# Spectral layer: transforms of 256 over 16 residues instead of 128 over 32, filters applied on the four row quarters of TensorE

## The chip, the cores and the metric

The program runs on all 8 cores of one Trainium2 chip. Each core handles a quarter of the output rows of one of the two batch entries, and computes the spectral layer of its batch entry in full. The metric is the device time in microseconds of the slowest core; lower is better.

## The reference

The model is a chain of layers over x of shape (2, 64, 64, 128): a selective-scan block, an exponential-average gate, linear attention, the spectral layer, additive attention and a mixture of experts. The change touches the spectral layer. With u the layer-normed input (4096 positions, 128 channels) and phi a table of 4096 x 16 filter taps:

```python
U_plus  = irfft(Vf[None, :, :, None] * rfft(u)[:, :, None, :])[:, :sl]
U_minus = irfft(Vf[None, :, :, None] * rfft(u * sgn)[:, :, None, :])[:, :sl] * sgn
out = einsum('btkd,k,kde->bte', U_plus, s, Mpp) + einsum('btkd,k,kde->bte', U_minus, s, Mpm)
out = out + compute_ar_u(Mu, u)      # three taps, 128x128 each
```

So every channel is convolved causally with 16 filters, over even and over odd lags, and the 2 x 16 results are mixed by 128x128 matrices (`m_plus`, `m_minus`) and summed.

## The kernel before

Layout is channels by positions, 128 x 4096 (`xt`). A position is written as block j times 2 RB plus a residue r and a parity. `spectral_ffn` (L1725) first normalizes, turns each residue's row to have j on partitions (`turn`), and transforms along j with a real DFT of length 2 NW (`expand`, L1860), storing the spectra to DRAM (`x_rows`). Before the change NW = 64 frequencies (transforms of 128) and RB = 32 residues. The filters' spectra (`phi_table`) were made once in `opening` (L229) and lie in DRAM.

The main loop runs over the frequencies. At each frequency the convolution over j is a product, and what is left is a small convolution over residues with real and imaginary parts: a matmul with 2 RB = 64 contracted rows. Even lags (`kind` 0) take rows 0 to 63 and odd lags (`kind` 1) rows 64 to 127. A value in float32 is split in two parts (`hi` by rounding to fp32r, `lo` the rest), and each product is made of three matmuls: hi by hi, hi by lo, lo by hi.

`convolve(c)` (L1948) is one of 256 steps: 3 pairs of matmuls, 64 rows by 512 columns (8 filters x 64), one of each pair on each half of the rows, into two PSUM banks `ps_z`. ScalarE rounds each bank to `z_hi` (`round_z`, L2007), VectorE makes `z_lo` from the bank and `z_hi` (L2039). `mix(m)` (L1968 to L1970) is 12 matmuls of 128 rows by 256 columns, which apply the matrices of two filters to four steps' results and add into `ps_o`; it runs MIX_LAG = 5 steps behind. Eight steps make a `duo` (two frequencies, even and odd outputs, two halves of the filters), and `copy_out` (L2015) moves a duo's output to `o_all`.

The order on each engine is the order in which the code is written. PE: convolve(c), mix(c - 5). ScalarE: round_z(c), with `round_phi` (L1996) on every second step, `round_x` (L1987) and `copy_out` once in eight. GpSimd: `phi_lo` (L2055) and `x_lo` (L2048). The SP queue fetches two frequencies' filters and spectra once their buffers were split. After the loop each residue's row is turned back (L2082), transformed back (`invert`, L2092) and added to `xt` (L2114).

## Time and profile before

| | us |
|---|---|
| three runs | 3254.97, 3260.34, 3380.32 (median 3260.34) |
| the profiled execution | 3250.34, span of its slowest core 3248.6 |
| main loop of the spectral layer in that span | 2207.2 to 2854.4 |

The page gives each engine's busy share over the whole span. The spectral layer is one of some ten stages that follow each other, so a share over the span says little about it; the stage is read by windows of the trace, and the order of its instructions by the timeline. In the timeline a row is a group of like instructions, with its start and the time to its last end; starts of neighbours, not durations, tell the pace, since matmuls are pipelined.

### The profile page before, as it was taken

The numbers are of one execution on the slowest core, as the hardware profiler recorded it, in microseconds if no ns is written. First come the engines' busy times: TensorE is split into PE (matmuls) and PEld (weight loads), VectorE is DVE, ScalarE is ACT, GpSimd is POOL, SyncE is SP. The second block draws the span as 40 slices with busy tenths as digits, with TensorE's granted clock in tenths as the row PEclk, the third lists the DMA queues.
The fourth block names the chain that finished last, engine by engine and source line by source line (L and its number), as shares of the span: only waits on it lengthen the run. The fifth ranks groups of instructions, "written<-read, shape, count | busy, mean of one in ns | idle before, by whom it ended". The sixth has DMA issues, their size and how long they took to land. (4 is left out here: it accounts for less than half of the span.)

```text
span 3248.6 us, 39650 instructions; the slowest of 8 cores (3233.9 to 3248.6 us)
## 1 busy us (share of the span) xinstructions
PE 2510.3 (77%) x12303; PEld 1243.7 (38%) x12303; DVE 2498.7 (77%) x2827; ACT 2315.5 (71%) x4294; POOL 1944.2 (60%) x873
## 2 busy tenths in 40 slices
PE   7567677776767677778677767779999999987776
PEld 3222222222222222222222223436777777753233
DVE  6779899899999999989999966745555555558883
ACT  2277878787878788878888753656666666659993
POOL 3279999999999999999999860003333333300001
PEclk9877888888888888787888779989999999989998
DMA  5153535353535344534353410033222222100000
GB/s 187 43 127 89 125 86 130 83 134 83 131 86 126 91 118 99 120 97 119 98 120 97 111 56 11 1 96 80 66 66 66 66 66 66 33 13 1 1 1 7
DMA packets 127858, 259.32 MB, mean 80 GB/s; under 512 B 22600, under 2 KB 48728, under 8 KB 126112
## 3 DMA queue, kind: packets, MB, share of 16 engines
q1 hardware_dynamic: 127648, 256.80, 32.0%
q8 instruction: 98, 1.61, 0.2%
q14 instruction: 112, 0.92, 0.1%
HBM read 111.42 MB, written 11.08 MB: 38 GB/s over the span
## 5 line engine op out<-in xcount | busy, mean ns | idle before, releaser
L1061 POOL TENSOR_TENSOR h<-h,c_rep 128x1024 f32<-128x1024 f32 x512 | 1198.8, 2366 | 102.1 <-ACT state L899 101.9
L1031 DVE TENSOR_TENSOR_SCAN h<-da_sb,state,ps_inflow 128x512 f32<-128x512 f32 x448 | 546.3, 1259 | 55.2 <-ACT da_sb L940 27.8
L737 PE MATMUL ps_y<-h,common_sb 128*32 128x512 f32 x2048 | 581.9, 753 | 8.6 <-POOL h L1061 8.6
L1031 DVE TENSOR_TENSOR_SCAN h<-ps_da,state,h 128x512 f32<-128x512 f32 x448 | 547.2, 1263 | 48.5 <-issue 34.2
L720 PE MATMUL ps_inflow<-common_sb,ub_tok 128*128 128x128 f32 x2048 | 379.0, 328 | 262.0 <-DVE h L1031 261.2
L2039 DVE TENSOR_TENSOR z_lo<-s_ps_z,z_hi 128x512 fp32r<-128x512 f32 x512 | 329.6, 686 | 315.2 <-ACT z_hi L2007 309.8
L644 POOL TENSOR_TENSOR h<-xt,b_rep 128x1024 f32<-128x1024 f32 x160 | 462.1, 2888 | 71.4 <-DMA xt<-poly 65.7
L720 PEld LDWEIGHTS ps_inflow<-common_sb,ub_tok 128*128 128x128 f32 x2048 | 267.9, 165 | 571.7 <-DVE h L1031 315.3
L888 ACT ACTIVATE ub_tok<-u_rows,b_tok 128x256 f32<-128x256 f32 x1024 | 452.1, 497 | 3.9 <-ACT u_rows L850 0.4
L2007 ACT ACTIVATE z_hi<-s_ps_z 128x512 fp32r<-128x512 f32 x512 | 278.1, 598 | 219.2 <-PE s_ps_o L1970 177.6
L2055 POOL TENSOR_TENSOR phi_lo<-phi_in,phi_hi 128x512 fp32r<-128x512 f32 x128 | 197.7, 1545 | 273.7 <-ACT phi_hi L1996 273.7
L940 ACT ACTIVATE da_sb<-d_rep,neg_a 128x512 f32<-128x512 f32 x512 | 338.6, 710 | 0.0
L899 ACT ACTIVATE state<-h 128x2 f32<-128x2 f32 x512 | 102.5, 200 | 321.6 <-DVE h L1031 320.0
L940 ACT ACTIVATE ps_da<-d_rep,neg_a 128x512 f32<-128x512 f32 x512 | 330.7, 680 | 0.0
L1968 PE MATMUL s_ps_o<-z_hi,m_hi 128*128 128x256 f32 x1024 | 314.3, 307 | 0.7 <-DVE z_lo L2039 0.7
L1970 PE MATMUL s_ps_o<-z_hi,m_lo 128*128 128x256 f32 x1024 | 289.9, 283 | 0.0
L1969 PE MATMUL s_ps_o<-z_lo,m_hi 128*128 128x256 f32 x1024 | 289.6, 283 | 0.0
L2048 POOL TENSOR_TENSOR x_lo<-x_in,x_hi 128x512 fp32r<-128x512 f32 x32 | 41.0, 1282 | 394.0 <-ACT x_hi L1987 394.0
L2608 POOL TENSOR_TENSOR gpart<-glate 128x256 f32<-128x256 f32 x8 | 5.8, 726 | 397.1 <-ACT glate L2563 396.5
L2257 ACT ACTIVATE th<-th 128x4096 f32<-128x4096 f32 (+3 forms) x80 | 236.0, 3027 | 7.7 <-DVE th L2312 7.7
L1968 PEld LDWEIGHTS s_ps_o<-z_hi,m_hi 128*128 128x128 f32 x1024 | 195.3, 191 | 91.8 <-issue 90.6
L2312 DVE TENSOR_SCALAR th<-g_rep,f_bias 128x1024 f32<-128x1024 f32 (+7 forms) x320 | 188.5, 655 | 41.2 <-PE ps_s L2291 40.6
(356 smaller groups left out, 4102.9 us busy)
## 6 DMA issues: line engine op xcount, KB each, us to landing
d_rep<-delta SPq DMA_DIRECT2D x512, 128.0 KB, 3.1
xt<-poly SPq DMA_DIRECT2D x512, 128.0 KB, 3.0
c_rep<-staged_bc SPq DMA_DIRECT2D x128, 256.0 KB
phi_in<-phi_table SPq DMA_DIRECT2D x128, 256.0 KB, 4.0
b_rep<-staged_bc SPq DMA_DIRECT2D x64, 256.0 KB
x_in<-x_rows SPq DMA_DIRECT2D x128, 64.0 KB, 3.0
xt<-in_x_cm_dram SPq DMA_DIRECT2D x8, 512.0 KB, 6.5
m_plus<-in_m_plus_dram SPq DMA_DIRECT2D x4, 1024.0 KB, 5.8
```

The lines of the kernel that those rows point to most:

```text
L644: return eng.tensor_tensor(h[x % HR][:, :, :], u_rep[:, q], halves(b_rep[:, hf, :], 2), ALU.mult)
L720: mm = pe.transpose(ps_r[f][:, i * P:(i + 1) * P], ub[hf][:, i, f * QUADS + q, :], identity)
L737: pe.matmul(ps_y[part * DB:(part + 1) * DB, f, :], cm("sum4"), h[x % HR][:, f, :], start=False, stop=(n >= PAIRS - KINDS * QUADS + KINDS * ...
L888: ins = act.activation(ub[hf][:, i, :, part * DB:(part + 1) * DB], u_tok[:, i, :].rearrange("p (g c) -> p g c", c=DB), ACT.Copy, scale=b_t ...
L940: act.activation(da[v % RING][:, :], d_rep[:, q, f, :], ACT.Exp, scale=neg_a[:, t // CB, f, n:n + 1]).then_inc(da_ready, 1)
L1031: dve.tensor_tensor_scan(h[x % HR][:, f, order], da[v % RING][:, order], inflow, start, ALU.mult, ALU.add).then_inc(scanned, 1)
L1061: pool.tensor_tensor(h[x % HR][:, :, :], h[x % HR][:, :, :], halves(c_rep[:, g, :], 2), ALU.mult).then_inc(hc_ready, 1)
L1968: pe.matmul(out, hi, z, start=(kh == 0 and k == 0 and kind == 0), stop=False)
L1969: pe.matmul(out, hi, rest, start=False, stop=False)
L1970: mm = pe.matmul(out, lo, z, start=False, stop=(kh == 1 and k == KH - 1 and kind == 1))
L2007: act.activation(z_hi[unit % 2][:, kind, :, c % 4, :].bitcast(R32), ps_z[c % 3][kind][:, :].rearrange("p (k r) -> p k r", k=KH), ACT.Copy) ...
L2039: dve.tensor_tensor(z_lo[unit % 2][:, kind, :, c % 4, :].bitcast(R32), ps_z[c % 3][kind][:, :].rearrange("p (k r) -> p k r", k=KH), z_hi[u ...
```

## The change

NW becomes 128 and RB 16. The contraction over residues has 2 RB = 32 rows, so that four products fit on TensorE's rows: even and odd lags, each for even and for odd outputs (`tile` 0 to 3, before a step each for even and odd outputs). The filters' rows are loaded twice, for either output. There are 128 steps; in each, two frequencies (`w`) x 3 products x 4 tiles = 24 matmuls of 32 rows by 256 columns, into four of six rotating PSUM banks. `mix(m)` covers four filters and has 24 matmuls; MIX_LAG is 2. Every second `round_phi` moves from ScalarE to GpSimd as a copy. The filters of four frequencies are fetched at once, in runs of 1 KB instead of 2 KB in DRAM. `expand` uses all 128 rows for each of the two parts of the spectrum, the inverse is a sum of two matmuls of 128 columns, and its scaling moved from `opening` into the spectral layer. The constants `dft` grow from 416 KB to 896 KB; they are loaded in `opening` and with the gate's statistics.

```diff
-    S4, K, AR, ALLM, RB, NW = 4, 16, 3, 16 * P, 32, 64
+    S4, K, AR, ALLM, RB, NW = 4, 16, 3, 16 * P, 16, 128
...
-    DUO = NW // 2
+    FOURS = NW // 4
...
+        def fetch(eng, four):
 
             for kind in range(2):
-                run = table[kind, 4 * w:4 * w + 1, K:K + RB * K]
-                eng.dma_start(phi_in[w % 4][2 * RB * kind:2 * RB * (kind + 1), :, :].rearrange("p (f r) k -> p f (r k)", f=2),
-                              bass.AP(tensor=run.tensor, offset=run.offset,
-                                      ap=[[K, RB], [2 * TB, 2], [TB, 2], [1, RB * K]])).then_inc(phi_loaded[w % 4], 16)
-
...
-                            return
-                        for h in range(2):
+                        rows, some = (P, 4) if m < NM - 1 else (NW - 1, 1)
+                        turns = ft("forward" if m < NM - 1 else "late")
+                        for f in range(2):
                             if m:
-                                pe.wait_ge(x_copied, 2 * m + h - 1)
-                            pe.matmul(ps_x[h][:, :, :], ft("forward")[NW * h:NW * (h + 1), :], tok[m % 2][NW * h:NW * (h + 1), :, :],
+                                pe.wait_ge(x_copied, 2 * m + f - 1)
+                            pe.matmul(ps_x[f][:, 0:some, :], turns[0:rows, NW * f:NW * (f + 1)], tok[m % 2][0:rows, 0:some, :],
                                       start=True, stop=True).then_inc(x_mul, 1)
...
-            ps_z = [[p2.ps(f"s_ps_z{s}{kind}", [P, CH]) for kind in range(2)] for s in range(3)]
+            ps_z = [p2.ps(f"s_ps_z{s}", [P, CH]) for s in range(ZB)]
-            MIX_LAG = 5
+            MIX_LAG = 2
...
+            def columns_of(some, c, tile):
+
+                kind, j = divmod(tile, 2)
+                return some[c // 2 % 2][:, kind, :, :, :].rearrange("p k (w j) r -> p j w k r", j=2)[:, j, 2 * (c % 2):2 * (c % 2) + 2]
+
+            def bank(c, tile):
+                return ps_z[(4 * c + tile) % ZB][:, :].rearrange("p (w k r) -> p w k r", w=2, k=KH)
...
+                    for four in range(2, FOURS):
+                        sp.wait_ge(phi_split, 4 * (four - 1))
+                        fetch(sp, four)
+                        sp.wait_ge(x_split, four - 1)
+                        fetch_x(sp, four)
...
 
-                        duo, v = c // 8, c // 2
-                        w, j = v % 2, c % 2
-                        pe.wait_ge(x_split, duo + 1)
-                        pe.wait_ge(phi_split, v + 1)
-                        if c >= 3:
-                            pe.wait_ge(z_split, 2 * (c - 3) + 2)
-                        for left, right, start, stop in ((x_hi, phi_hi, True, False), (x_hi, phi_lo, False, False),
-                                                         (x_lo, phi_hi, False, True)):
-                            for kind in range(2):
-                                rows = slice(2 * RB * kind, 2 * RB * (kind + 1))
-                                mm = pe.matmul(ps_z[c % 3][kind][:, :], left[duo % 2][rows, w, j, :].bitcast(R32),
-                                               right[v % 4][rows, :, :].rearrange("p k r -> p (k r)").bitcast(R32),
-                                               start=start, stop=stop)
+                        four, duo = c // 4, c % 2
+                        pe.wait_ge(x_split, four + 1)
+                        pe.wait_ge(phi_split, c + 1)
+                        for w in range(2):
+                            for left, right, start, stop in ((x_hi, phi_hi, True, False), (x_hi, phi_lo, False, False),
+                                                             (x_lo, phi_hi, False, True)):
+                                for tile in range(4):
+                                    if w == 0 and start and 4 * c + tile >= ZB:
+                                        pe.wait_ge(z_split, 4 * c + tile - ZB + 1)
+                                    rows = slice(KR * tile, KR * (tile + 1))
+                                    mm = pe.matmul(bank(c, tile)[:, w, :, :].rearrange("p k r -> p (k r)"),
+                                                   left[four % 2][rows, 2 * duo + w, :].bitcast(R32),
+                                                   right[c % 4][rows, w, :, :].rearrange("p k r -> p (k r)").bitcast(R32),
+                                                   start=start, stop=stop)
                         mm.then_inc(convolved, 1)
...
 
-                        unit, q = divmod(m, 4)
-                        for k in (2 * q, 2 * q + 1):
+                            if kh == 0 and four >= 2:
+                                pe.wait_ge(o_copied, four - 1)
...
+                    def round_phi(c):
+
+                        act.wait_ge(phi_loaded[c // 4 % 2], 64 * (c // 8 + 1))
+                        if c >= 4:
+                            act.wait_ge(convolved, c - 3)
+                        act.activation(phi_hi[c % 4][:, :, :, :].bitcast(R32), filters(phi_in, c), ACT.Copy).then_inc(phi_rounded, 1)
 
                     def round_z(c):
 
-                        unit = c // 4
                         act.wait_ge(convolved, c + 1)
-                        if unit >= 2:
-                            act.wait_ge(mixed, unit - 1)
-                        for kind in range(2):
-                            act.activation(z_hi[unit % 2][:, kind, :, c % 4, :].bitcast(R32),
-                                           ps_z[c % 3][kind][:, :].rearrange("p (k r) -> p k r", k=KH),
-                                           ACT.Copy).then_inc(z_rounded, 1)
-
...
-                        if c % 8 == 3 and duo + 1 < DUO:
-                            round_x(duo + 1)
-                        if c % 8 == 5 and duo >= 1:
-                            copy_out(duo - 1)
-                    copy_out(DUO - 1)
+                        if c % 2 == 0 and c + 4 < STEPS:
+                            round_phi(c + 4)
+                        four = c // 4
+                        if c % 4 == 1 and four + 1 < FOURS:
+                            round_x(four + 1)
+                        if c % 4 == 2 and four >= 1:
+                            copy_out(four - 1)
+                    copy_out(FOURS - 1)
...
-                                              ps_z[c % 3][kind][:, :].rearrange("p (k r) -> p k r", k=KH),
-                                              z_hi[unit % 2][:, kind, :, c % 4, :], ALU.subtract).then_inc(z_split, 1)
+                        for tile in range(4):
+                            dve.wait_ge(z_rounded, 4 * c + tile + 1)
+                            dve.tensor_tensor(columns_of(z_lo, c, tile).bitcast(R32), bank(c, tile),
+                                              columns_of(z_hi, c, tile), ALU.subtract).then_inc(z_split, 1)
...
+                        if c % 2:
+                            pool.wait_ge(phi_loaded[c // 4 % 2], 64 * (c // 8 + 1))
+                            if c >= 4:
+                                pool.wait_ge(convolved, c - 3)
+                            pool.tensor_copy(phi_hi[c % 4][:, :, :, :].bitcast(R32), filters(phi_in, c)).then_inc(phi_by_pool, 1)
+                            pool.wait_ge(phi_by_pool, c // 2 + 1)
+                        else:
+                            pool.wait_ge(phi_rounded, c // 2 + 1)
+                        pool.tensor_tensor(phi_lo[c % 4][:, :, :, :].bitcast(R32), filters(phi_in, c),
+                                           phi_hi[c % 4][:, :, :, :], ALU.subtract).then_inc(phi_split, 1)
 
                     rest_of_x(0)
```

The order on PE, in the steady part of the main loop; first before (a row is one or more like matmuls, output <- inputs, partitions x columns):

```order
L1970 MATMUL s_ps_o<-z_hi,m_lo 128x256
L1948 MATMUL s_ps_z<-phi_hi,x_hi 128x512 x2
L1948 MATMUL s_ps_z<-phi_lo,x_hi 128x512 x2
L1948 MATMUL s_ps_z<-phi_hi,x_lo 128x512 x2
L1968 MATMUL s_ps_o<-z_hi,m_hi 128x256
L1969 MATMUL s_ps_o<-z_lo,m_hi 128x256
L1970 MATMUL s_ps_o<-z_hi,m_lo 128x256
```

and now:

```order
L1983 MATMUL s_ps_o<-z_hi,m_lo 128x256
L1960 MATMUL s_ps_z<-phi_hi,x_hi 128x256 x4
L1960 MATMUL s_ps_z<-phi_lo,x_hi 128x256 x4
L1960 MATMUL s_ps_z<-phi_hi,x_lo 128x256 x4
L1960 MATMUL s_ps_z<-phi_hi,x_hi 128x256 x4
L1960 MATMUL s_ps_z<-phi_lo,x_hi 128x256 x4
L1960 MATMUL s_ps_z<-phi_hi,x_lo 128x256 x4
L1981 MATMUL s_ps_o<-z_hi,m_hi 128x256
L1982 MATMUL s_ps_o<-z_lo,m_hi 128x256
L1983 MATMUL s_ps_o<-z_hi,m_lo 128x256
```

A step's convolution has gone from 6 matmuls of 512 columns to 24 of 256, its mixing from 12 to 24 matmuls, and the steps from 256 to 128.

The order on ScalarE over one `duo`, before:

```order
L2007 ACTIVATE z_hi<-s_ps_z 128x8x64 x2
L2015 ACTIVATE o_all<-s_ps_o 128x64x2 x2
L2007 ACTIVATE z_hi<-s_ps_z 128x8x64 x2
L1996 ACTIVATE phi_hi<-phi_in 128x512
L2007 ACTIVATE z_hi<-s_ps_z 128x8x64 x4
L1996 ACTIVATE phi_hi<-phi_in 128x512
L2007 ACTIVATE z_hi<-s_ps_z 128x8x64 x4
L1996 ACTIVATE phi_hi<-phi_in 128x512
L2007 ACTIVATE z_hi<-s_ps_z 128x8x64 x2
L1987 ACTIVATE x_hi<-x_in 128x512
L2007 ACTIVATE z_hi<-s_ps_z 128x8x64 x2
L1996 ACTIVATE phi_hi<-phi_in 128x512
```

and over the four frequencies that take its place:

```order
L2015 ACTIVATE z_hi<-s_ps_z 128x2x8x32 x4
L2007 ACTIVATE phi_hi<-phi_in 128x512
L2021 ACTIVATE o_all<-s_ps_o 128x32x4 x2
L2015 ACTIVATE z_hi<-s_ps_z 128x2x8x32 x8
L2007 ACTIVATE phi_hi<-phi_in 128x512
L2015 ACTIVATE z_hi<-s_ps_z 128x2x8x32 x4
L2000 ACTIVATE x_hi<-x_in 128x512
```

Both rounds have 16 roundings of z (128 x 512 each), one of x and one copy out. Of four roundings of filters two are left on ScalarE. On GpSimd the same round has four `phi_lo` and one `x_lo` as before, and now two copies of filters, each ahead of its own `phi_lo`.

## Rows read from the trace of the kernel before

**Rows 1.** The page: busy time, share of the span, instructions.
```profile
PE 2510.3 (77%) x12303; PEld 1243.7 (38%) x12303; DVE 2498.7 (77%) x2827; ACT 2315.5 (71%) x4294; POOL 1944.2 (60%) x873
```
**Rows 2.** Timeline: first and last matmul of the main loop.
```profile
2207.21 0.79 PE L1948 MATMUL s_ps_z<-phi_hi,x_hi 64*128 64x512 f32 x2 [5.06 <-POOL phi_lo L2055]
...
2854.40 0.28 PE L1970 MATMUL s_ps_o<-z_hi,m_lo 128*128 128x256 f32 x1
```
**Rows 3.** Windows of the main loop: busy time by engine, clock, DMA share, GB/s.
```profile
2300.00:2500.00 200.00, 200.00 (x1432) 157.20 (x1432) 101.58 (x159) 131.13 (x227) 73.20 (x50) 1.00 0.28 67
```
**Rows 4.** Who waited for whom in the main loop, 2250 to 2800 us.
```profile
ACT z_hi L2007 <- PE s_ps_o L1970: 156.9, 55, 3.1
```
**Rows 5.** Timeline of one step: start, length, engine, line, operation, shape, count.
```profile
2499.44 0.28 PE L1970 MATMUL s_ps_o<-z_hi,m_lo 128*128 128x256 f32 x1
...
2499.65 0.50 PE L1948 MATMUL s_ps_z<-phi_hi,x_hi 64*128 64x512 f32 x2
...
2499.76 0.19 PEld L1948 LDWEIGHTS s_ps_z<-phi_lo,x_hi 64*128 64x128 f32 x2
...
2499.99 0.40 PE L1948 MATMUL s_ps_z<-phi_lo,x_hi 64*128 64x512 f32 x2
...
2500.22 0.39 PE L1948 MATMUL s_ps_z<-phi_hi,x_lo 64*128 64x512 f32 x2
...
2500.54 0.39 PE L1968 MATMUL s_ps_o<-z_hi,m_hi 128*128 128x256 f32 x1
...
2500.76 0.28 PE L1969 MATMUL s_ps_o<-z_lo,m_hi 128*128 128x256 f32 x1
...
2500.88 0.29 PE L1970 MATMUL s_ps_o<-z_hi,m_lo 128*128 128x256 f32 x1
...
2502.17 0.50 PE L1948 MATMUL s_ps_z<-phi_hi,x_hi 64*128 64x512 f32 x2
```
**Rows 6.** Instruction groups of the main loop: count, busy, mean ns, idle before.
```profile
L2039 DVE TENSOR_TENSOR z_lo<-s_ps_z,z_hi 128x512 fp32r<-128x512 f32 x435 | 280.3, 686 | 267.2 <-ACT z_hi L2007 262.4
...
L2007 ACT ACTIVATE z_hi<-s_ps_z 128x512 fp32r<-128x512 f32 x435 | 236.4, 597 | 189.0 <-PE s_ps_o L1970 156.9 <-PE s_ps_z L1948 32.1
...
L2055 POOL TENSOR_TENSOR phi_lo<-phi_in,phi_hi 128x512 fp32r<-128x512 f32 x109 | 168.5, 1546 | 240.1 <-ACT phi_hi L1996 240.1
...
L1996 ACT ACTIVATE phi_hi<-phi_in 128x512 fp32r<-128x512 f32 x109 | 121.3, 1113 | 0.0
...
L2048 POOL TENSOR_TENSOR x_lo<-x_in,x_hi 128x512 fp32r<-128x512 f32 x28 | 35.9, 1282 | 107.7 <-ACT x_hi L1987 107.7
...
L1987 ACT ACTIVATE x_hi<-x_in 128x512 fp32r<-128x512 f32 x28 | 17.7, 632 | 0.0
...
L2015 ACT ACTIVATE o_all<-s_ps_o 128x128 f32<-128x128 f32 x54 | 12.9, 315 | 0.0
```
**Rows 7.** DMA issues: size of each, median us to landing.
```profile
phi_in<-phi_table SPq DMA_DIRECT2D x128, 256.0 KB, 4.0
...
dft_first<-in_dft_dram SPq DMA_DIRECT2D x1, 416.0 KB, 3.8
```
**Rows 8.** Timeline of the opening's table matmuls; the page's GB/s by 40ths.
```profile
8.79 10.60 PE L229 MATMUL ps_f<-phi_sb,dft_first 64*128 64x512 f32 x12 [8.79 <-DMA dft_first<-in_dft_dram]
...
GB/s 187 43 127 89 125 86 130 83 134 83 131 86 126 91 118 99 120 97 119 98 120 97 111 56 11 1 96 80 66 66 66 66 66 66 33 13 1 1 1 7
```
**Rows 9.** Timeline: two blocks of `expand` in a row.
```profile
2173.21 1.52 PE L1860 MATMUL s_ps_x<-s_tok,dft_sb 64*128 64x512 f32 x4
...
2175.25 1.35 PE L1860 MATMUL s_ps_x<-s_tok,dft_sb 64*128 64x512 f32 x4
```
**Rows 10.** Timeline at two other places: the transforms back, and a later stage.
```profile
2859.35 0.97 PEld L2092 LDWEIGHTS s_ps_i<-dft_back,spec_rows 128*128 128x128 f32 x8
...
2859.46 1.00 PE L2092 MATMUL s_ps_i<-dft_back,spec_rows 128*128 128x64 f32 x8
...
2990.64 0.38 PEld L2291 LDWEIGHTS ps_s<-th,w 128*32 128x32 f32 x16
```

More of the change, by code:

```diff
@@ L225, in _ @@
                         pe.matmul(pg[:, 0:2], cm("gmat"), ex[:, :], start=True, stop=True).then_inc(group_ready, 1)
-                    kind, side, past = m // 4, m // 2 % 2, m % 2
+                    kind, side = divmod(m, 4)
                     if m >= 4:
                         pe.wait_ge(table_copied, m - 3)
-                    pe.matmul(ps_f[m % 4][:, :], ft("table", (2 * past + side) * P, P)[0:NW, :],
-                              taps[:, kind, :, :], start=True, stop=True).then_inc(table_mul, 1)
+                    for past in range(2):
+                        mm = pe.matmul(ps_f[m % 4][:, past * RB * K:(past + 1) * RB * K], ft("table", (4 * past + side) * P, P),
+                                       taps[:, kind, :, :], start=True, stop=True)
+                    mm.then_inc(table_mul, 1)
             @block.scalar
@@ L275, in _ @@
                 dve.wait_ge(spread, 2 * S4)
-                dve.wait_ge(phi_loaded, 32)
-                part, scaled = (some.rearrange("p (c j) -> p c j", j=NW // CB)
-                                for some in (ft("inverse", 0, NW), chosen.back[:, :]))
-                choose(dve.tensor_tensor(scaled, part, inside(chosen.gain[:, :], NW // CB), ALU.mult))
                 for i in range(NC):
@@ L1796, in _ @@
                         sp.dma_start(m_in[:, par, :], chosen.m[par]).then_inc(m_loaded, 16)
-                    for w in range(4):
-                        fetch(sp, w)
+                    for four in range(2):
+                        fetch(sp, four)
                     sp.wait_ge(m_loaded, 32)
@@ L1814, in _ @@
                                           reach[:, c:c + 1], None, ALU.mult).then_inc(masked, 1)
+                    for side in range(2):
+                        dve.tensor_tensor(back[:, side, :].rearrange("p (c j) -> p c j", c=CB),
+                                          ft("inverse", side * NW, NW).rearrange("p (c j) -> p c j", c=CB),
+                                          inside(gain[:, :], NW // CB), ALU.mult).then_inc(back_ready, 1)
                     for t in range(NC):
@@ L1961, in mix @@
-                        out = ps_o[duo % 2][:, 0:2 * P]
-                        for k in (2 * q, 2 * q + 1):
+                            if kh == 0 and four >= 2:
+                                pe.wait_ge(o_copied, four - 1)
+                        out = ps_o[four % 2][:, 0:2 * P]
+                        for k in range(4 * q, 4 * q + 4):
                             for kind in range(2):
@@ L2083, in turn, with invert @@
                         mm.then_inc(rows_turned, 1)
[L2085 to L2089 removed]
+                    def invert(r):
+                        g = r // 2
+                        pe.wait_ge(rows_kept, r + 1)
+                        if g >= 3 and r % 2 == 0:
                             pe.wait_ge(x_added, g - 2)
[L2091 to L2092 removed]
+                        for par in range(2):
+                            for side in range(2):
+                                mm = pe.matmul(ps_i[g % 3][:, r % 2, par, :], got[r % 3][:, par, side, :], back[:, side, :],
+                                               start=(side == 0), stop=(side == 1))
```

244 lines of the change are left out of this document (109 added, 135 removed).

## The prediction

> **What bounds the kernel now.** The page comes first. TensorE is busy for 77% of the span and VectorE for as much [rows 1], but the stages follow each other, so this is no bound of the stage that changes. The main loop of the spectral layer runs from 2207.2 to 2854.4 us [rows 2], 647.2 us or a fifth of the span. Second, the windows: there TensorE is busy in all 200 of 200 us, at a granted clock of 1.00, which is 2.4 GHz; ScalarE has 131, VectorE 102, GpSimd 73, and the DMA engines a share of 0.28 [rows 3]. Third, the waits: what ScalarE waits for is mostly a matmul of the mixing [rows 4], and VectorE waits for ScalarE. TensorE alone sets this loop.
>
> Fourth, the timeline of a step [rows 5]. A step starts at 2499.65 and the next at 2502.17: 2.52 us, 256 times 645 us, which with about 2 us of slower start is the loop. Inside it:
> - pairs of 64-row matmuls start 0.23 apart (2499.99 to 2500.22). At 2.4 GHz 512 columns alone take 0.213. The second of a pair is in the same row (x2), so the two halves of the rows work together;
> - matmuls of the mixing start 0.12 apart (2500.76 to 2500.88); 256 columns take 0.107;
> - the changes between the two kinds cost 0.39 in a step: the first pair takes 0.34 (2499.65 to 2499.99) for 0.23, since its weights are not loaded ahead (the next load starts only at 2499.76); the last pair takes 0.32 to the first mixing matmul; this one takes 0.22 (to 2500.76) for 0.12; and 0.21 for 0.12 passes from the last mixing matmul (2499.44) to the next convolution.
>
> The sum is 3 x 0.23 + 12 x 0.12 + 0.39 = 2.52.
>
> **The change: TensorE.** There are half as many steps, with 24 mixing matmuls of the same shape in each, so that the mixing stays at 3072 matmuls and 369 us. The convolution had 768 pairs of 512 columns; it has 768 quads of 256. No row shows four row quarters at once. The nearest are a single matmul of 256 columns (0.12, that is 0.013 over its columns) and the pair (0.23, 0.02 over). A quad cannot be cheaper than 0.12; at 0.008 more for each further tile it would be 0.143; at worst, with four banks written at once, it takes as long as a pair of twice its columns, 0.23. I take 0.135. The changes of kind cost 0.39 as before, but 128 times instead of 256. A step is 6 x 0.135 + 24 x 0.12 + 0.39 = 4.08 us, 128 of them 522, for 645: **123 us less**. With 0.12 it would be 134 less, with 0.23 it would be 50 less.
>
> **Who must keep up with 4.08 us.** A rounding of z costs ScalarE 0.543 us (236.4/435), a `z_lo` VectorE 0.644 (280.3/435) [rows 6]; four steps need 16 of each, as eight did. ScalarE: 16 x 0.543 + 2 x 1.11 + 0.63 + 2 x 0.24 = 12.0 of 16.3 us. Its fullest step has the filters and the copy out as well: 2.17 + 1.11 + 0.48 = 3.76, under 4.08. VectorE: 10.3. GpSimd: four `phi_lo` at 1.55, one `x_lo` at 1.28, and two copies that no row shows; as they read one operand less than `phi_lo`, I put them between 0 and 1.55: at most 10.6 of 16.3. A filter of GpSimd's may start when the step four earlier is convolved, and has 3 steps (12 us) for its 3.1 us.
>
> The tightest wait is the mixing's. mix(2u) wants the z_lo of all four tiles of step 2u + 1. These end 0.05 + 0.60 + 4 x 0.644, about 3.3 us, after that step's last convolution matmul ends. In between TensorE has one mixing and one convolution, so that it asks 3.9 us after. There are 0.6 us to spare, and convolve(c + 1), which wants two of the four tiles of step c, has about as much. I allow nothing for it here.
>
> **The change: DMA.** The bytes of the loop stay. The share of 0.28 rises by 645/522 to 0.35, and if a run of 1 KB took as long as one of 2 KB, to 0.69. A fetch lands 4.0 us after its issue [rows 7] and is asked for about four steps (16 us) later. It is covered; without that cover each fetch would cost what is left of it in 32 rounds.
>
> **The change: outside the loop.** `dft` has 480 KB more; at the 187 GB/s of the first slice [rows 8] this is 2.6 us. The opening's twelve table matmuls wait for it from the start [rows 8] and ScalarE's last step is behind them, so 2.6 us come in full; with the gate's statistics it comes again, behind VectorE's own work, for 0 to 2.6, say 1.3. In `expand` a block goes from 2173.21 to 2175.25 [rows 9], with two pairs on halves, float32; now both parts take all rows, one after the other. Of twice 0.86 us of columns, 1.7, and four turns, 0.4, a block becomes about 2.3 us: 8 x 0.3, 2.4 us. The transforms back have eight matmuls of 128 columns for eight of 64 in a group; those of 64 already start 0.11 apart with their loads (x8 in 1.00) [rows 10], and 128 float32 columns take 0.107: nothing, within 1 us. VectorE's product with `gain`, moved behind the masks, lies beside the turns. Together **8 us more**.
>
> **Sum.** 3250.3 - 123 + 8 = 3135 in the terms of the profiled execution. The two close runs of the three shown are 3255.0 and 3260.3, 5 and 10 us above it. I forecast 3140.
>
> **Rivals.**
> - *Instructions don't come fast enough.* A step now has 48 matmuls and 48 loads in 4.08 us, 43 ns each. The loop now runs at 200 us/2864, 70 ns each [rows 3]. In the transforms back eight loads and eight matmuls start evenly, 0.11 for two, 56 ns each [rows 10], although nothing but their columns should hold them. For it: no long stretch that I found is faster. Against it: 16 loads, with matmuls between, start within 0.27 us (0.38 less a last load of 0.11) in a later stage [rows 10]; but that may be a store that filled during a wait. At 56 ns a step is 5.38 us and the loop 688: 43 + 8 more, 3306 with the same offset. Of this the Trainium skill, page "TensorE: Matmul & The Clock Gate", section on decode and dispatch, says that without hardware decode a MATMUL takes about 62 ns of the sequencer. As an estimate from that page, 48 matmuls would need 2.98 us of a step, which would change nothing; only if loads cost as much, 5.95, would it bind.
> - *The quarters do not overlap* (the rival on the other side). If each 32-row matmul with its load takes the 0.12 of a single one, a step is 24 x 0.12 + 2.88 + 0.39 = 6.15 us, the loop 787: 142 + 8 more, 3405. The kernel becomes slower from 0.285 us a quad on. Against it stands that the halves do overlap [rows 5].
> - *The banks are drained too slowly.* The results are written in runs of 32 for 64 elements, the copy out with a stride of two. If this makes evacuation 20% dearer, ScalarE's fullest step is 4.2 us and VectorE's last tile ends 3.8 us after, so the 0.6 us are gone. TensorE would wait perhaps 0.5 us in each of 64 units: 32 us, 3172. Six banks for four tiles leave little play for it. The Trainium skill, page "TensorEngine Tiling (Array Packing)", section on the PSUM bottleneck, warns that after a speedup from tiling the copies out of PSUM may become the bound; only this rival, not the sum, follows from it.
>
> **How the numbers follow.** The forecast has 66 in 100, slow draining 12, the supply of instructions 12, no overlap 6; 4 are left for what I do not see. The range runs from a quad of 0.12 with none of the losses outside (3140 - 11 - 8, with some room 3110) to a quad of 0.23 (3140 + 73, with some waits 3225), and takes in slow draining; left out are the supply, the missing overlap and part of the rest, 2 in 10. A measurement tells about 2% here, so faster means below 3195. Faster: 66 and 10 of slow draining, 76. Slower, above 3325, which the supply reaches from 58 ns an instruction on: the 6, and 4 of the supply, 10. Within 2%: 14.
>
> **What would show it.** In the new timeline quads start about 0.135 apart with 24 loads in six groups; steps start 4.08 apart; the window shows TensorE busy all the time at 1.00, ScalarE near 0.74 of it; no wait of TensorE for `z_lo`. Supply: matmuls and loads of a quad start evenly spread, tens of ns apart, and mixing matmuls too. No overlap: quads 0.48 apart. Draining: gaps ahead of mixing or of the first quad, put down to `z_lo`. It is wrong above all if quads are dearer than twice a single matmul.

## The result and the profile after

| | before | after |
|---|---|---|
| median | 3260.34 us | 3130.49 us |
| range of the runs | 3254.97 to 3380.32 | 3122.62 to 3231.85 |
| profiled execution | 3250.34 | 3122.62 |
| main loop, first to last matmul | 647.5 | 516.2 |

The changed kernel is faster: the ratio is 0.9589, with the interval from 0.9559 to 0.9618. The upper ends of both ranges are executions in which a die ran at a lower clock, and the ratios leave such ones out. Forecast were 3140 us, with 3110 to 3225 as the range. The page's busy time and shares of the profiled execution's slowest core:

```profile
PE 2376.4 (76%) x13857; PEld 1218.6 (39%) x13857; DVE 2490.0 (80%) x2828; ACT 2248.4 (72%) x4231; POOL 2014.3 (65%) x937
```

TensorE has 134 us less than in [rows 1], and its share is as before, since the span shrank as much. The main loop in the timeline (start, length, what ran), as [rows 2]:

```profile
2209.33 0.59 PE L1960 MATMUL s_ps_z<-phi_hi,x_hi 32*128 32x256 f32 x4 [4.68 <-POOL phi_lo L2065]
...
2725.29 0.28 PE L1983 MATMUL s_ps_o<-z_hi,m_lo 128*128 128x256 f32 x1
```

From 2209.33 to 2725.57 it takes 516.2 us, 131 less than the 647.5 of before. The rest of the span seems to pay 3 back (3248.6 - 3120.8 = 128 less in all), but these are the spans of two different cores. In the mean over all eight cores the span is 132.6 shorter and the loop 131.6, and what lies outside the loop differs by up to 26 us from core to core of one run; so no cost outside the loop shows. The window of the main loop, as [rows 3] (busy time and number of instructions of TensorE's matmuls and loads, VectorE, ScalarE and GpSimd, then the granted clock, the DMA share and GB/s), and all that waited for more than 1 us between 2250 and 2650, as [rows 4]:

```profile
2300.00:2500.00 200.00, 200.00 (x2414) 186.70 (x2413) 125.56 (x203) 140.54 (x267) 121.48 (x90) 1.00 0.44 82
```
```profile
POOL x_lo L2052 <- ACT x_hi L2000: 161.9, 26, 6.2
DVE z_lo L2044 <- ACT z_hi L2015: 150.4, 101, 1.5
ACT z_hi L2015 <- PE s_ps_z L1960: 120.2, 101, 1.9
```

TensorE is still busy all the time at 2.4 GHz, and waits for nothing. It now takes 2414 matmuls and 2413 loads in 200 us, 41 ns each, for 70 before. ScalarE waits for the convolution, 120 us of 400, and VectorE for ScalarE.

One step, as [rows 5]:

```profile
2500.59 0.28 PE L1983 MATMUL s_ps_o<-z_hi,m_lo 128*128 128x256 f32 x1
2500.80 0.19 PEld L1960 LDWEIGHTS s_ps_z<-phi_hi,x_hi 32*128 32x128 f32 x4
2500.80 0.39 PE L1960 MATMUL s_ps_z<-phi_hi,x_hi 32*128 32x256 f32 x4
...
2501.02 0.28 PE L1960 MATMUL s_ps_z<-phi_lo,x_hi 32*128 32x256 f32 x4
...
2501.14 0.28 PE L1960 MATMUL s_ps_z<-phi_hi,x_lo 32*128 32x256 f32 x4
...
2501.25 0.29 PE L1960 MATMUL s_ps_z<-phi_hi,x_hi 32*128 32x256 f32 x4
...
2501.37 0.29 PE L1960 MATMUL s_ps_z<-phi_lo,x_hi 32*128 32x256 f32 x4
...
2501.49 0.29 PE L1960 MATMUL s_ps_z<-phi_hi,x_lo 32*128 32x256 f32 x4
...
2501.71 0.39 PE L1981 MATMUL s_ps_o<-z_hi,m_hi 128*128 128x256 f32 x1
...
2501.93 0.28 PE L1982 MATMUL s_ps_o<-z_lo,m_hi 128*128 128x256 f32 x1
...
2502.05 0.28 PE L1983 MATMUL s_ps_o<-z_hi,m_lo 128*128 128x256 f32 x1
...
2504.77 0.39 PE L1960 MATMUL s_ps_z<-phi_hi,x_hi 32*128 32x256 f32 x4
```

The next step begins at 2504.77, after 3.97 us. Four matmuls are one row (x4), and the next four start 0.115 to 0.12 later (2501.02, 2501.14, 2501.25, 2501.37, 2501.49). A quad of four 32-row matmuls takes what a single matmul of the mixing takes. The changes of kind stand as they did: 0.22 for the first quad (2500.80 to 2501.02), 0.22 from the last quad to the mixing (2501.49 to 2501.71), 0.22 for the first mixing matmul, and 0.21 from the last mixing matmul to the next quad. Less one 0.12 each they are 0.39. The step is 6 x 0.118 + 24 x 0.12 + 0.385 = 3.97.

The groups of the other engines between 2250 and 2650 (count, busy time, mean ns, idle before), as [rows 6], and two kinds of fetch (KB each, us to landing), as [rows 7]:

```profile
L2044 DVE TENSOR_TENSOR z_lo<-s_ps_z,z_hi 128x512 fp32r<-128x512 f32 x403 | 250.4, 684 | 150.4 <-ACT z_hi L2015 150.4
...
L2015 ACT ACTIVATE z_hi<-s_ps_z 128x512 fp32r<-128x512 f32 x403 | 208.6, 604 | 120.2 <-PE s_ps_z L1960 120.2
...
L2061 POOL CAST phi_hi<-phi_in 128x512 fp32r<-128x512 f32 x50 | 55.3, 1106 | 0.0
```
```profile
phi_in<-phi_table SPq DMA_DIRECT2D x128, 256.0 KB, 6.0
...
dft_first<-in_dft_dram SPq DMA_DIRECT2D x1, 896.0 KB, 8.2
```

The strided copies out of the banks are no dearer: a rounding of `z` costs 208.6/403 = 0.518 us of ScalarE (0.543 before), a `z_lo` 0.621 (0.644).

### The profile page after: what moved, and what is told of

The parts are those of the page before. It is cut to its first block and busy times, and to the rows that moved or that the text cites. A ratio compares the mean times of both kernels' runs of the same rounds, so it can differ in the third digit from the quotient of the medians.

```text
span 3120.8 us, 42511 instructions; the slowest of 8 cores (3094.6 to 3120.8 us)
## 1 busy us (share of the span) xinstructions
PE 2376.4 (76%) x13857; PEld 1218.6 (39%) x13857; DVE 2490.0 (80%) x2828; ACT 2248.4 (72%) x4231; POOL 2014.3 (65%) x937
## 5 line engine op out<-in xcount | busy, mean ns | idle before, releaser
L733 PE MATMUL ps_y<-h,common_sb 128*32 128x512 f32 x2048 | 576.0, 737 | 17.2 <-POOL h L1057 17.2
L2044 DVE TENSOR_TENSOR z_lo<-s_ps_z,z_hi 128x512 fp32r<-128x512 f32 x512 | 318.0, 684 | 196.0 <-ACT z_hi L2015 196.0
L2015 ACT ACTIVATE z_hi<-s_ps_z 128x512 fp32r<-128x512 f32 x512 | 265.0, 604 | 156.5 <-PE s_ps_z L1960 156.5
L1981 PE MATMUL s_ps_o<-z_hi,m_hi 128*128 128x256 f32 x1024 | 303.2, 296 | 0.2 <-DVE z_lo L2044 0.2
L640 DVE TENSOR_TENSOR h<-xt,b_rep 128x1024 f32<-128x1024 f32 x96 | 200.0, 2083 | 7.6 <-DMA xt<-poly 7.6
L1981 PEld LDWEIGHTS s_ps_o<-z_hi,m_hi 128*128 128x128 f32 x1024 | 195.5, 191 | 17.2 <-DVE z_lo L2044 0.4
```

What stands on the lines that cost most here:

```text
L640: return eng.tensor_tensor(h[x % HR][:, :, :], u_rep[:, q], halves(b_rep[:, hf, :], 2), ALU.mult)
L733: pe.matmul(ps_y[part * DB:(part + 1) * DB, f, :], cm("sum4"), h[x % HR][:, f, :], start=False, stop=(n >= PAIRS - KINDS * QUADS + KINDS * ...
L1981: pe.matmul(out, hi, z, start=(kh == 0 and k == 0 and kind == 0), stop=False)
L2015: act.activation(columns_of(z_hi, c, tile).bitcast(R32), bank(c, tile), ACT.Copy).then_inc(z_rounded, 1)
L2044: dve.tensor_tensor(columns_of(z_lo, c, tile).bitcast(R32), bank(c, tile), columns_of(z_hi, c, tile), ALU.subtract).then_inc(z_split, 1)
```

## The experiments

The loop is always measured on one core, from the first matmul of the convolution to the end of the last one of the mixing: 647.5 before, 516.2 after. The eight cores of a run agree on it within 1 us in most runs and within 4 in all, but for two cores of `a_four_banks`. `b_lump`, `a_split`, `a_cut_late` and `a_act_rounds` were run four to ten times, the others once, so that these are read by their loops alone.

**1. What a change of kind costs (`b_lump`).** The kernel before, two convolutions and then two mixings:

```diff
-            MIX_LAG = 5
+            MIX_LAG = 4
...
-                    for c in range(STEPS + MIX_LAG):
+                    for c in range(0, STEPS + MIX_LAG, 2):
                         if c < STEPS:
                             convolve(c)
+                            convolve(c + 1)
                         if c >= MIX_LAG:
                             mix(c - MIX_LAG)
+                            mix(c - MIX_LAG + 1)
```

> The kernel before, with two convolve steps and then two mix steps written in a row (MIX_LAG 4 in place of 5), so that the changes between the 64-row pairs and the 128-row matmuls are half as many, as in the changed kernel; shapes and counts are those of before. Theory of terms (a kind change and back costs 0.39 us, a pair 0.23, a mixing matmul 0.12): two steps take 6 x 0.23 + 24 x 0.12 + 0.39 = 4.65 us for 5.04, the loop 597 us for 647.5, about 50 us less than before. Rival (the number of changes does not matter, quads do it all): the loop stays at 645 to 648. Rival (the changes are the whole gain): the loop comes near 516.

Median 3212.91, ratio to before 0.9809 (0.975 to 0.9867): by the total alone, whether it is 2% faster stays unclear. The loop took 597.5 on each of the eight cores, with TensorE busy all the time at 1.00, 50.0 less for 128 changes there and back: 0.39 each. More than a third of the gain comes from the steps being half as many, and is to be had without any row quarters.

**2. The same term put back into the changed kernel (`a_split`, `a_cut_late`).** `a_split` issues three quads, twelve mixing matmuls, three quads, twelve mixing matmuls. `a_cut_late` leaves the mixing and its wait where they were, as far as it can: only the last three mixing matmuls of the step before stand between the two halves of the convolution. Its order of issue:

```diff
-                    for c in range(STEPS + MIX_LAG):
+                    for c in range(STEPS + MIX_LAG + 1):
                         if c < STEPS:
-                            convolve(c)
-                        if c >= MIX_LAG:
-                            mix(c - MIX_LAG)
+                            convolve(c, 0)
+                        if c > MIX_LAG:
+                            mix(c - MIX_LAG - 1, 1)
+                        if c < STEPS:
+                            convolve(c, 1)
+                        if MIX_LAG <= c < STEPS + MIX_LAG:
+                            mix(c - MIX_LAG, 0)
```

> The changed kernel with each step cut in two: 3 quads, 12 mixing matmuls, 3 quads, 12 mixing matmuls, so that the kinds change as often as before the change. Theory of terms: a step takes 3.97 + 0.385 = 4.36 us, the loop about 49 us more than the 516 of the changed kernel, 565; 3172 to 3180 in all. Rival (changes cost nothing by themselves): 516 as it is.

> The changed kernel with each step's six quads cut in two by the last 3 mixing matmuls of the mix before, so that the kinds change twice in a step while 21 of 24 mixing matmuls still lie between the end of a convolution and the next. The first cut version put 12 between them and took 139 us more, of which about 90 were put down to waits for z_lo. Theory (a change of kind and back costs 0.385 us, the rest was drain): a step of 4.36 us, loop about 565, 49 us more than 516, without waits for z_lo; total near 3175. Rival (the changes cost far more on quarters than on halves): again 100 us or more.

`a_split`: 3286.71, ratio 1.0048 (1.0013 to 1.0084), loop 664.8, 149 more than after, where 49 were expected. The waits and the window show what came with it:

```profile
PEld s_ps_o L1983 <- DVE z_lo L2047: 30.7, 39, 0.8
PEld s_ps_z L1961 <- DVE z_lo L2047: 22.6, 78, 0.3
PE s_ps_o L1983 <- DVE z_lo L2047: 22.6, 39, 0.6
```
```profile
2300.00:2500.00 200.00, 185.13 (x1867) 154.94 (x1866) 96.60 (x156) 108.13 (x205) 95.12 (x70) 1.00 0.34 63
```

TensorE now waits for `z_lo`, in the mixing as well as ahead of the convolution, and is no longer busy all the time: between the half of the convolution that completes the banks and the matmul that wants them there are 12 mixing matmuls fewer. So the run mixed two causes, and only says that the play for draining is small. Idle time of TensorE makes about half of the 100 us that are left (15 of 200 in the window). The other half is waiting too, hidden in busy time: in one half step three matmuls of the first quad start at 2504.08 and the fourth, whose bank is not free, at 2504.56, while the other quarters keep the engine busy. From its start to the mixing a half of the convolution takes 0.95 us in the mean, for 0.56 in `a_cut_late`; 0.40 in each of 256 makes the 100 us, and the mixing between takes what it should. `a_cut_late` takes next to nothing of the play away: 3181.69, ratio to before 0.9721 (0.9689 to 0.9754), the loop 564.6, 48.4 more than after, TensorE busy all the time.

```profile
2300.00:2500.00 200.00, 200.00 (x2206) 175.37 (x2203) 114.23 (x184) 128.11 (x241) 104.84 (x78) 1.00 0.42 80
```

48.4/128 is 0.38 for a change there and back, the same from the other side.

**3. How far the quarters overlap (`a_one_quarter`, `a_two_quarters`, `a_inturn`).** Two kernels put the four tiles on one or on two row quarters; they leave the operands of the other quarters out of the computation, with the same number and shape of matmuls. A third keeps the quarters but issues three matmuls of one quarter in a row:

```diff
-                                    rows = slice(KR * tile, KR * (tile + 1))
+                                    rows = slice(0, KR)
```
```diff
-                                    rows = slice(KR * tile, KR * (tile + 1))
+                                    rows = slice(2 * KR * (tile % 2), 2 * KR * (tile % 2) + KR)
```
```diff
-                            for left, right, start, stop in ((x_hi, phi_hi, True, False), (x_hi, phi_lo, False, False),
-                                                             (x_lo, phi_hi, False, True)):
-                                for tile in range(4):
+                            for tile in range(4):
+                                for left, right, start, stop in ((x_hi, phi_hi, True, False), (x_hi, phi_lo, False, False),
+                                                                 (x_lo, phi_hi, False, True)):
```

> The changed kernel with all four tiles' matmuls taking rows 0 to 31 for both operands (the other three quarters' operands are left out of the computation; counts, shapes, banks and all other work stay). The run with the tiles outside the products showed that the order inside a step does not matter: TensorE started matmuls of different quarters side by side although the program had three of one quarter in a row. Theory (the saving is the overlap between quarters): with one quarter nothing can overlap, 24 x 0.118 = 2.83 us for 0.71, a step of about 6.1 us, loop near 785, total near 3395. Rival (a contraction of 32 rows is cheap by itself): loop 516, total 3125.

> The changed kernel with tiles 0 and 2 on rows 0 to 31 and tiles 1 and 3 on rows 64 to 95 (the other quarters' operands are left out; counts, shapes and banks stay). Theory of overlap by quarter: two streams of 12 matmuls each at 0.118, 1.42 us for 0.71 in a step, 4.68 us a step, loop near 606, total near 3215. Rival (as many as four may run at once wherever they lie): loop 516.

> The changed kernel with the loop over tiles outside the loop over the three products, so that three matmuls in a row use the same row quarter before the next quarter comes. Theory (a quad is cheap because four neighbours in the program use four quarters): 24 matmuls at 0.12 instead of 6 quads at 0.118, a step of 2.88 + 2.88 + 0.39 = 6.15 us, loop near 790, total near 3400. If a following matmul on another quarter can still overlap, every third one does: 16 x 0.12, a step near 5.2, loop near 670. Rival (short contraction alone makes them cheap): the loop stays near 516.

Two quarters: 3227.09 us, the loop 608.8, 92.6 more, and 92.6/(128 x 6) = 0.12: the second round of a quad costs one whole matmul. One quarter: 3530.61, the loop 913, where 785 were expected. Its window:

```profile
2300.00:2500.00 200.00, 200.00 (x1362) 191.14 (x1361) 69.56 (x112) 77.81 (x147) 67.02 (x50) 0.85 0.24 47
```

TensorE is busy all the time, but the granted clock is 0.85 where the windows of the other kernels show 1.00: TensorE runs some 30% of the time at 1.2 GHz (0.85 = 1 - 0.3/2). All eight cores have it, with 909 to 913 us for the loop, while the stages ahead of the loop and behind it have the granted clock of the other runs. In the trace the matmuls on the one quarter start 0.120 apart at the full clock and 0.213 at the half one. 785/0.85 is 923, so the clock accounts for the excess of 128 and some 10 more, and 785 is about right for the missing overlap. With this clock, the change without the overlap would have been a loss of 8%.

`a_inturn` was expected some 280 us above after and took 518.8 (3129.79 us in all), the same as after. Its timeline:

```profile
2501.26 0.41 PE L1960 MATMUL s_ps_z<-phi_hi,x_hi 32*128 32x256 f32 x4
2501.49 0.30 PE L1960 MATMUL s_ps_z<-phi_lo,x_hi 32*128 32x256 f32 x4
2501.61 0.30 PE L1960 MATMUL s_ps_z<-phi_hi,x_lo 32*128 32x256 f32 x4
2501.72 0.31 PE L1960 MATMUL s_ps_z<-phi_hi,x_hi 32*128 32x256 f32 x4
```

The program has all three products of one quarter (`phi_hi` by `x_hi`, `phi_lo` by `x_hi`, `phi_hi` by `x_lo`), then those of the next. The chip started the first matmul of all four quarters within 0.03, then the second of all four, with the same 0.12 between. The theory of a strict order of starts fell with this run, though not that of the overlap. The Trainium skill, page "TensorE: Matmul & The Clock Gate", part 3 on packing small matmuls, says that matmuls start and end in program order and only loads are pulled ahead. Here the trace disagrees, and the measurement decides: matmuls of different row quarters passed each other.

**4. What sets 0.12 (`a_half_conv`, `a_half_mix`).** Half the columns in the convolution, or in the mixing, from the third step or the third group of four frequencies on; the results of the columns left out are missing:

```diff
+                        some = KH if c < 2 else KH // 2
...
-                                                   right[c % 4][rows, w, :, :].rearrange("p k r -> p (k r)").bitcast(R32),
+                                                   right[c % 4][rows, w, 0:some, :].rearrange("p k r -> p (k r)").bitcast(R32),
```
```diff
-                        out = ps_o[four % 2][:, 0:2 * P]
+                        some = 8 if four < 2 else 4
+                        out = ps_o[four % 2][:, 0:some * KR]
...
-                                z, rest = (some[unit % 2][:, kind, k, :, :].rearrange("p i r -> p (i r)").bitcast(R32)
+                                z, rest = (part[unit % 2][:, kind, k, 0:some, :].rearrange("p i r -> p (i r)").bitcast(R32)
```

> The changed kernel with the convolution's matmuls over 128 columns instead of 256 from the third step on (four of the eight filters' results are left out, stale banks are evacuated as before). Theory A (the loading of weights sets a quad's pace: the first load of a step takes 0.10 to 0.11 us before the next starts): quads stay near 0.118 apart, the loop near 516, perhaps 505. Theory B (the columns set it): quads at 0.06 apart, 0.35 us less a step, loop near 470.

> The changed kernel with the mixing matmuls over 128 columns instead of 256 (half of the frequencies' results are left out from the third round on; counts and all other work stay). The halved convolution took its quads from 0.118 to 0.112 us only. Theory A (loading the weights, about 0.11 us, paces the mixing too): 0.11 to 0.115 for 0.12, a step 0.15 to 0.25 us shorter, loop 485 to 497. Theory B (columns pace the mixing): 0.06 each, TensorE gives 2.5 us a step and ScalarE with 3.0 becomes the bound, loop near 390.

The convolution's half saved 10.9 (loop 505.3; 3121.05 us), the mixing's 27.6 (488.6; 3111.24 us). The timelines of both:

```profile
2503.02 0.28 PE L1961 MATMUL s_ps_z<-phi_lo,x_hi 32*128 32x128 f32 x4
2503.13 0.28 PE L1961 MATMUL s_ps_z<-phi_hi,x_lo 32*128 32x128 f32 x4
2503.24 0.28 PE L1961 MATMUL s_ps_z<-phi_hi,x_hi 32*128 32x128 f32 x4
```
```profile
2500.74 0.27 PE L1983 MATMUL s_ps_o<-z_lo,m_hi 128*128 128x128 f32 x1
2500.85 0.28 PE L1984 MATMUL s_ps_o<-z_hi,m_lo 128*128 128x128 f32 x1
2500.96 0.28 PE L1982 MATMUL s_ps_o<-z_hi,m_hi 128*128 128x128 f32 x1
```

128 columns still start 0.11 apart, although they take only 0.053 us at this clock, a quarter of the 0.213 that 256 columns took at the half clock in experiment 3. So it is hardly the columns that hold matmuls of 128. The load of 128 columns of weights ahead of each is the likely bound. The Trainium skill, same page, section on LDWEIGHTS, gives a load's time as its columns over 1.2, from which 0.107 us for 128 is an estimate; the 0.11 here agree. No run changed the loads alone, so that a fixed price of some 0.11 for a load with its matmul is not ruled out. With 256 columns both kinds are near two bounds at once: the columns at 2.4 GHz, and this one. Whatever it is, the four quarters pay it side by side: the four loads of a quad start together as its matmuls do.

**5. The play of the banks (`a_four_banks`).** Four banks instead of six for `z`:

```diff
-    ZB = 6
+    ZB = 4
```

> The changed kernel with four rotating PSUM banks for the convolution instead of six. The next step's tile 3 then waits for the z_lo of tile 3 of the step before, which ends about 3.3 us after that step's last matmul, while TensorE comes back after 2.9 + 0.1 us. Theory (ScalarE and VectorE have about 0.6 us of play, and it is the six banks that give it): TensorE waits 0.2 to 0.5 us in each of 128 steps, the loop is 25 to 65 us longer. Rival (drain is no limit at all): 516.

3193.47 us. The slowest cores had a lower granted clock than in the runs compared with, so the loop is read on core 4, which has the usual one:

```profile
core 0: 3187.9 us, clock 0.823
...
core 4: 3154.5 us, clock 0.873
```

There the loop took 544.5, 28.3 more, 0.22 a step, within what was expected. TensorE is busy all the time and no wait of it is listed, since three quarters run on while the fourth waits for its bank: in a step of the trace three matmuls start at 2503.49 and the fourth at 2503.71, and the convolution takes 1.12 us to the mixing, for 0.91 (2500.80 to 2501.71) with six banks. With six banks nothing is left to gain: there it is 0.91 in every step of the steady part.

**6. Whether GpSimd's share of the roundings matters (`a_act_rounds`).** ScalarE rounds all filters:

```diff
-                    for c in (0, 2):
+                    for c in range(4):
                         round_phi(c)
...
-                        if c % 2 == 0 and c + 4 < STEPS:
+                        if c + 4 < STEPS:
                             round_phi(c + 4)
```

> The changed kernel with all roundings of filters back on ScalarE, as before the change, and no copies on GpSimd. ScalarE then has 12.0 + 2.2 = 14.3 us of work in 15.9 us; its fullest steps have 2.1 + 1.14 + 0.65 = 3.9 and 3.8 us for 3.97. Theory (TensorE is the only bound, the move of copies only made room): loop 516 to 525, total within 0.3% of the changed kernel. Rival (the move of copies is needed for the gain): loop 545 or more.

3136.38, ratio to before 0.9569 (0.9438 to 0.97), the loop 515.5: nothing. ScalarE has 166.11 us of the 200 instead of 140.54:

```profile
2300.00:2500.00 200.00, 200.00 (x2413) 186.70 (x2413) 125.53 (x203) 166.11 (x293) 94.44 (x64) 1.00 0.46 85
```

**7. The larger table (`b_padded`).** The kernel before, with 960 columns more in `dft` that nothing reads:

```diff
+                 ("unused", np.zeros((P, 960), f))])
```

> The kernel before with 960 unused columns (480 KB) added to the constants dft, so that they are as large as in the changed kernel; everything else is as before. In the changed kernel the table matmuls started 2.5 to 4.8 us later and still ended at the same 24 us. Theory (the load costs time, and the narrower table matmuls, which ran partly at the high clock, gave it back): here the matmuls start near 13 us, keep their 10.6 us, and the stage that follows starts 3 to 5 us later than the 27.7 of before. Rival (something else hides it): it starts at 27 to 28 again.

3268.91 us. The table's matmuls in the opening, with the padded table (core 4) and then in the changed kernel (core 0), for 8.79 and 10.60 in [rows 8]:

```profile
10.45 10.61 PE L229 MATMUL ps_f<-phi_sb,dft_first 64*128 64x512 f32 x12 [10.45 <-DMA dft_first<-in_dft_dram]
...
21.50 3.78 PE L229 MATMUL ps_f<-phi_sb,dft_first 64*128 64x512 f32 x4
```
```profile
13.61 8.47 PE L229 MATMUL ps_f<-phi_sb,dft_first 128*128 128x256 f32 x24 [13.61 <-DMA dft_first<-in_dft_dram]
...
22.05 1.97 PE L229 MATMUL ps_f<-phi_sb,dft_first 128*128 128x256 f32 x8
```

The start differs much from core to core, so the means over all eight count. Before, the matmuls start between 8.8 and 10.6, at 9.8 in the mean; with the padded table between 10.3 and 13.7, at 11.9, 2.1 later, where 13 was expected. The stage behind starts at 30.5 in the mean, for 28.6 before: 1.9 us, under the 3 to 5 expected. In the changed kernel the matmuls start at 12.0, 2.3 later than before, and yet the stage behind starts at 27.8, almost one us earlier. The 8192 columns (each float32 matmul has two rows in the trace) that took 14.4 us in matmuls of 512 (8.79 to 19.39 and then 3.78) take 10.4 in matmuls of 256.

It is not the width that makes them faster. Before, all of them start 0.853 apart, 1.67 ns a column, and with the padded table too. Those of 256 start 0.427 apart at first, which is 1.67 ns a column again, and from 19.74 on 0.216 apart, half of that. On core 4 the same turn comes at 17.2. Two windows on core 0, with the matmuls and loads of this line alone (13 matmuls reach into the 5 us, 9 into the 1.5):

```profile
14.00:19.00 5.00, 5.00 (x13) 3.92 (x13) 1.00 1.00 309
20.00:21.50 1.50, 1.50 (x9) 1.32 (x8) 1.00 1.06 405
```

This is the step between the two clock levels. The clock column shows 1.00 in both windows, but the trace has no entry of the clock before 19.76 on core 0 and 17.15 on core 4, where the first one says full; in the kernel before, the first comes only at 34.5, behind this stage. So TensorE reached the high clock within this stage in the changed kernel, and not in the kernel before. No run shows why: it was busy from the first table matmul on in both, on 128 rows now and on 64 before.

## Why the prediction was right, and where it was off

- **The bound.** Right: TensorE alone set the loop, before and after, and in its steady part it waits for nothing.
- **The quad.** It was put at 0.135, between 0.12 and 0.23, and is 0.118. The term was mis-sized: 6 x 0.017 x 128 = 13 us too many. I had added 0.008 for each further tile. Its four matmuls start within 0.01 of each other in the steady part, and the quarters of the next quad follow in the same way, so that a further tile costs a quad nothing that the timeline shows. The convolution fell from 256 x 3 x 0.23 = 177 to 128 x 6 x 0.118 = 91, by 86 us.
- **The changes of kind.** 0.39 for a step, half as often, as forecast: measured with 50.0 in `b_lump` and 48.4 in `a_cut_late`. They gave 51 us of the gain.
- **The loop.** Forecast 123 less, measured 131. 86 + 51 is 137; the loop's start keeps some 6 of it, since 128 x 3.97 is 508 and the loop takes 516.2, 8 us more, where 2 were known. The steady step's missing 13 us are so partly given back. The first quads start 0.21 apart (2209.68, 2209.89, 2210.11), nearly twice 0.12, because the loop starts at 1.2 GHz and keeps it longer than before (rows below). The granted clock is 0.50 for the first 12.0 us of the loop (to 2221.4), where it was so for 5.0; all eight cores show it. In these 12.0 us TensorE is busy for 9.7. As an estimate, half of these and the 2.3 of waits (for `phi_lo` and `z_lo`) make 7 of the 8 us. TensorE had stood still for 4.68 us ahead of the loop (5.06 before), and waits 0.94 and 1.29 us in its first steps (0.40, 0.23 and 0.70 before); why the clock came back later than before was not tested.
- **Keeping up.** ScalarE was put at 12.0 of 16.3, 0.74 of the time, and has 0.70, VectorE 0.63; the filters' copy, put between 0 and 1.55, is 1.11. The 0.6 us of play at the mixing sufficed; `a_split` and `a_four_banks` show that there is not much more.
- **DMA.** The share was put at 0.35, and at 0.69 if short runs cost as much as long ones. It is 0.44, and a fetch of filters lands after 6.0 us instead of 4.0: the DMA engines need 0.44/0.35, a quarter more time for the same bytes. The runs of 1 KB in place of 2 KB are the likely reason, though no run changed them alone. The fetches of `x`, whose runs are as before, land later too (5.9 us for 3.1), from the same queue. With 16 us of cover it cost nothing.
- **Outside the loop.** This was the weakest step. Of the 8 us, 3 came by the slowest cores' spans, and none by the mean over all cores. `expand` cost 1.2 (18.6 for 17.4) and not 2.4: a block takes 2.16 us instead of 2.04, where 2.3 were forecast. The transforms back took 0.6 (21.6 for 21.0 from the first turn to the last), as bounded. The gate's statistics, put at 0 to 2.6, cost nothing: from the gate's first instruction on ScalarE to its first matmul with `wb_sb` are 8.96 us in both kernels (2004.31 to 2013.27, 2006.79 to 2015.75). The opening, put at 2.6 "in full", cost nothing: the load makes the matmuls start 2.3 later in the mean, near what I had, but I took their own time as unchanged, and they became 4 us faster, as more than half of them run at the high clock now. That the two cancel was luck. `b_padded` shows that the load alone would have cost 1.9.

So the two errors had the same sign, 8 in the loop and 5 outside, together about the 12 by which the profiled execution's 3122.62 is under the sum of 3135. The median lies 8 above it, and not 5 as taken, and so 9.5 under the forecast. Of the rivals, the supply of instructions fell (41 ns each over the window, for the 56 taken), the missing overlap fell (`a_one_quarter`), and slow draining fell (roundings of `z` at 0.518).

The loop's first microseconds in windows, in the changed kernel and then in the kernel before (columns as in the result's window):

```profile
2209.00:2212.00 3.00, 1.73 (x26) 1.50 (x26) 0.34 (x1) 0.97 (x2) 2.92 (x4) 0.50 0.00 0
...
2218.00:2221.00 3.00, 3.00 (x18) 2.77 (x15) 2.03 (x4) 2.66 (x5) 3.00 (x3) 0.50 1.08 226
2221.00:2224.00 3.00, 3.00 (x40) 2.73 (x40) 0.46 (x1) 0.72 (x2) 2.92 (x3) 0.94 1.01 170
```
```profile
2210.00:2213.00 3.00, 2.60 (x16) 1.70 (x12) 2.31 (x5) 3.00 (x6) 1.58 (x2) 0.63 0.51 110
2213.00:2216.00 3.00, 2.07 (x13) 1.21 (x14) 2.33 (x5) 3.00 (x6) 0.51 (x1) 1.00 0.98 224
```

A block of `expand` and of the transforms back in the timeline, as [rows 9, 10]:

```profile
2168.33 1.88 PE L1861 MATMUL s_ps_x<-s_tok,dft_sb 128*128 128x512 f32 x4
...
2170.49 1.88 PE L1861 MATMUL s_ps_x<-s_tok,dft_sb 128*128 128x512 f32 x4
```
```profile
2729.10 1.06 PE L2103 MATMUL s_ps_i<-dft_back,spec_rows 128*128 128x128 f32 x8
```

Left open: why the clock rises within the opening's table matmuls now and did not before, and why it comes back 7 us later in the loop; no run was made for either.

## What to carry to other kernels

A product with 32 rows can use the four row quarters at the price of one matmul, as long as each also loads its own weights: here four matmuls of 256 columns in 0.118 us, with 0.12 for every round that has to be made a second time. Look at the number of changes between kinds of matmul at the same time, since a change there and back costs 0.39 us at 2.4 GHz: grouping two steps gave 50 us, to compare with the 131 that the whole change took off the loop, in an edit of a few lines. And when work is regrouped around a wait, count what lies between the matmul that completes a bank and the one that wants its contents; with twelve matmuls fewer there TensorE stood still for 15 of 200 us, and as much again was lost with one row quarter waiting and the others busy, which the engine's busy time hides.

## What was not expected of the hardware

- Matmuls of different row quarters don't start in program order: with three of one quarter in a row, the four quarters' matmuls still start side by side, and nothing is lost (518.8 for 516.2).
- A float32r matmul of 256 columns and one of 128 start 0.12 and 0.11 apart; halving the columns of three quarters of the loop's matmul time gained 27.6 us of some 370.
- TensorE took one instruction, a load or a matmul, every 41 ns in the mean over 200 us.
- With the convolution's matmuls on a single quarter, TensorE being busy all the time, the granted clock fell to 0.85; with two quarters it stayed at 1.00.
- The same table matmuls start 1.67 ns a column apart in the opening of the kernel before, on 64 rows, to their end, and 0.84 ns apart from 19.74 on when they take 128 rows: the high clock came within the stage in one kernel and not in the other. In the loop's first 12.0 us the granted clock was 0.50, for 5.0 before.
